# Attention, layer 0: softmax denominators from running sums of e, the other half of the keys' work in full float32

### What does this kernel compute?

```python
def layer0(x, wq, wk, wv, gamma):         # x: (4, 256, 64, 64), n = 4096, D = 32
    xf = x.reshape(b, c, n)
    q, k, v = wq @ xf, wk @ xf, wv @ xf   # 32, 32 and 256 rows
    attn = softmax(einsum('bdi,bdj->bij', q, k), axis=-1)
    return gamma * einsum('bcj,bij->bci', v, attn) + x

def layer1(x, wf, bf, wg, bg, wh, bh, wv, bv, gamma):
    f, g, h = wf @ xf + bf, wg @ xf + bg, wh @ xf + bh      # 32 rows each
    attn = softmax(einsum('bcq,bck->bqk', f, g), axis=-1)
    return gamma * (wv @ einsum('bck,bqk->bcq', h, attn) + bv) + x
```

### Which lines change?

The second exp of the row tiles is gone: row tiles now give maxima alone. GpSimd adds each e tile to a running sum of its block (total), TensorE multiplies that by a column of ones at the block's end (count_l), and VectorE takes the reciprocal; the factor is thus made at the end of each block, no longer in its middle. In own blocks e is split by ScalarE (hi) and VectorE (lo), by GpSimd no longer. In the other blocks e is not split: four tiles at a time are multiplied in full float32, 64 columns wide, even and odd keys into different halves of the bank. The e tiles have rings of 4 (own) and 8 (other), the split ones of 5. In the opening two blocks are projected first, ScalarE makes most copies, GpSimd stacks q of the other blocks (the last three during the main loop), four warm-up matmuls replace two, and row tiles 20 to 31 are computed twice.

```diff
--- before
+++ after
-RING = 6
+OWN_RING, OTHER_RING, SPLIT_RING = 4, 8, 5
+GROUP = 4
+LATE = (-1, -1, 0, 0)
 AHEAD, SPLIT_AHEAD = 5, 4
+TOTAL_AHEAD = 2
...
+WARM_FROM, ROW_WARM = 20, 1
+
+Q_STACKS = (20, 70, 134)
...
+def order_of_sums():
+
+    done, count = {}, 0
+    for t, (unit, j) in enumerate(TILES):
+        if unit < NOWN:
+            count += 1
+            done[t] = count
+        elif j % GROUP == GROUP - 1:
+            count += 1
+            for key in range(j - GROUP + 1, j + 1):
+                done[SLOT[unit, key]] = count
+    return done
+
+
+def order_of_totals():
+
+    done, count = {}, 0
+    for t, (unit, j) in enumerate(TILES):
+        if j:
+            count += 1
+            done[t] = count
+            if j == 1:
+                done[SLOT[unit, 0]] = count
+    return done
+
+
+SUMMED, TOTALLED = order_of_sums(), order_of_totals()
...
-        j = 16 if own else 11
-        plan("tensor", SLOT[unit, j], "turn_factor", unit)
-        plan("act", SLOT[unit, j] + 1, "put_factor", unit)
+        last = SLOT[unit, KT - 1]
+        plan("tensor", last + LATE[0], "count_l", unit)
+        plan("dve", last + LATE[1], "factor", unit)
+        plan("tensor", last + LATE[2], "turn_factor", unit)
+        plan("act", last + LATE[3], "put_factor", unit)
...
-SPLITS = ("daacbccccccccccccccccadaccccccccccccccacaccaccabccbdbdccbcacccac"
...
+SPLITS = ("bbbbbbbbbbbbbbbbbbbbbbbbbbbbbbbbbbbbbbbbbbbbbbbbbbbbbbbbbbbbbbbb"
...
+HI, LO = zip(*(WAYS[way if unit < NOWN else "w"] for way, (unit, j) in zip(SPLITS, TILES)))
...
+        p_hi = sb("p_hi", [P, SPLIT_RING, QB], F32R)
+        p_lo = sb("p_lo", [P, SPLIT_RING, QB], F32R)
+        e_own = sb("e_own", [P, OWN_RING, QB])
+        e_other = sb("e_other", [P, OTHER_RING, QB])
...
+            def stack_q(unit):
+
+                cut, done = at(unit), 3 * (unit - NOWN)
+                q = raw[2 * D:STACK, at(unit - NOWN)]
+                eng.wait_ge(qk_hi, 2 * ARRIVAL.index(unit) + 2)
+                eng.tensor_copy(qs[2 * D:3 * D, cut], q).then_inc(q_stacked, 1)
+                eng.wait_ge(q_stacked, done + 1)
+                eng.tensor_tensor(qs[D:2 * D, cut], q, qs[2 * D:3 * D, cut].bitcast(F32), ALU.subtract)\
+                   .then_inc(q_stacked, 1)
+                eng.wait_ge(q_stacked, done + 2)
+                eng.tensor_copy(qs[0:D, cut], qs[2 * D:3 * D, cut].bitcast(F32)).then_inc(q_stacked, 1)
+                eng.wait_ge(q_stacked, done + 3)
...
+            split_xt(0)
+            eng.wait_ge(xt_ok, 1)
+            stack_q(NOWN)
+            for i in range(1, XT_FIRST):
                 split_xt(i)
 
+            def add_to_total(t):
+                unit, j = TILES[t]
+                if j == 0:
+                    return
+                kind, idx = kind_of(unit)
+                eng.wait_ge(exp_ok, t + 1)
+                if j == 1:
+                    if idx:
+                        eng.wait_ge(l_counted[kind], idx)
+                    eng.tensor_tensor(total[:, kind, :], e_of(SLOT[unit, 0]), e_of(t), ALU.add).then_inc(total_ok, 1)
+                else:
+                    eng.wait_ge(total_ok, TOTALLED[SLOT[unit, j - 1]])
+                    eng.tensor_tensor(total[:, kind, :], total[:, kind, :], e_of(t), ALU.add).then_inc(total_ok, 1)
+
+            for t in range(TOTAL_AHEAD):
+                add_to_total(t)
             for t in range(NT):
                 if t % XT_PIECE == 0 and t // XT_PIECE < 16 - XT_FIRST:
                     split_xt(XT_FIRST + t // XT_PIECE)
+                if t in Q_STACKS:
+                    eng.wait_ge(total_ok, sum(j > 0 for unit, j in TILES[:t + TOTAL_AHEAD]))
+                    eng.wait_ge(xt_ok, min(XT_FIRST + t // XT_PIECE + 1, KT // XT_PIECE))
+                    if "pool" in LO[:t]:
+                        eng.wait_ge(lo_ok["pool"], nth(LO, "pool", t - 1))
+                    stack_q(NOWN + 1 + Q_STACKS.index(t))
...
+                if t + TOTAL_AHEAD < NT:
+                    add_to_total(t + TOTAL_AHEAD)
...
-                    before = row_before(k)
-                    if before < ROWS0:
-                        eng.wait_ge(rowsum_ok, before + 1)
-                    else:
-                        eng.wait_ge(rowmax_ok, before + 1)
+                    eng.wait_ge(rowmax_ok, row_before(k) + 1)
                 layer1 = unit >= LAYER1
                 keys, block_at = (ks1, unit - LAYER1) if layer1 else (ks, unit)
+                if NOWN <= unit < NBLK and (s, c) == (0, 0):
+                    eng.wait_ge(q_stacked, 3 * (unit - NOWN + 1))
                 if layer1 and s == 0:
                     eng.wait_ge(fg_ok, fg_steps(max(stacked(c), stacked(block_at))))
+                for _ in range(ROW_WARM if WARM_FROM <= k < FIRST_ROWS else 0):
+                    eng.matmul(row_bank(k), qs[0:STACK, 0:P], keys[0:STACK, at(c)], start=True, stop=True)
...
+            def count_l(unit):
+                kind, idx = kind_of(unit)
+                take_aux(l_step[kind], idx + 1)
+                eng.wait_ge(total_ok, TOTALLED[SLOT[unit, KT - 1]])
+                for s in range(SUB):
+                    mm = eng.matmul(aux[:, 0, s:s + 1], total[:, kind, s * P:(s + 1) * P], ones[:, 0:1],
+                                    start=(s == 0), stop=(s == SUB - 1), skip_group_check=True)
+                mm.then_inc(l_counted[kind], 1)
+
...
-                    if j == 0 and unit > NOWN:
+                    if j % GROUP != GROUP - 1:
+                        return
+                    eng.wait_ge(exp_ok, t + 1)
+                    if j == GROUP - 1 and unit > NOWN:
                         eng.wait_ge(gsum_ok, 2 * (unit - NOWN) - 1)
-                    if HI[t] == "whole":
-                        mm = eng.matmul(acc[:, 0, :], u_st[:, j, :].bitcast(F32), e_t[:, t % RING, :],
-                                        start=(j == 0), stop=(j == KT - 1))
-                    else:
-                        eng.matmul(acc[:, 0, :], u_st[:, j, :], hi, start=(j == 0), stop=False)
-                        mm = eng.matmul(acc[:, 0, :], u_st[:, j, :], lo, start=False, stop=(j == KT - 1))
+                    for key in range(j - GROUP + 1, j + 1):
+                        half = slice(key % 2 * 2 * D, (key % 2 + 1) * 2 * D)
+                        mm = eng.matmul(acc[half, 0, :], u_st[:, key, :], e_of(SLOT[unit, key]),
+                                        start=(key < 2), stop=(key >= KT - 2))
...
-            for _ in range(2):
+            for _ in range(4):
...
-            def rowsum(k):
-                unit, s, c = ROWS[k]
-                kind, _ = kind_of(unit)
-                eng.wait_ge(rowmax_ok, k + 1)
-                eng.activation(row_bank(k), row_bank(k), ACT.Exp, bias=negmax[:, kind, s, c:c + 1],
-                               accum_out=lpart[:, kind, s, c:c + 1]).then_inc(rowsum_ok, 1)
...
             def exps(t):
                 eng.wait_ge(st_psum, t + 1)
-                if t >= RING:
-                    eng.wait_ge(pv_done, t - RING + 1)
-                eng.activation(e_t[:, t % RING, :], st[:, t % 2, :], ACT.Exp).then_inc(exp_ok, 1)
+                own = TILES[t][0] < NOWN
+                if own and NTH[t] >= OWN_RING:
+                    last = OWN_TILES[NTH[t] - OWN_RING]
+                    eng.wait_ge(total_ok, TOTALLED[last])
+                    eng.wait_ge(lo_ok[LO[last]], nth(LO, LO[last], last))
+                if not own and NTH[t] >= OTHER_RING:
+                    last = OTHER_TILES[NTH[t] - OTHER_RING]
+                    eng.wait_ge(total_ok, TOTALLED[last])
+                    eng.wait_ge(pv_done, SUMMED[last])
+                eng.activation(e_of(t), st[:, t % 2, :], ACT.Exp).then_inc(exp_ok, 1)
...
-                eng.wait_ge(wgt_ok[kind], idx + 1)
-                eng.tensor_tensor(wl[:, kind, :, :], wgt[:, kind, :, :], lpart[:, kind, :, :], ALU.mult)\
-                   .then_inc(l_step[kind], 1)
-                eng.wait_ge(l_step[kind], 3 * idx + 1)
-                eng.tensor_reduce(lsum[:, kind, :], wl[:, kind, :, :], AX.X, ALU.add).then_inc(l_step[kind], 1)
-                eng.wait_ge(l_step[kind], 3 * idx + 2)
-                eng.reciprocal(linv[:, kind, :], lsum[:, kind, :]).then_inc(l_step[kind], 1)
+                eng.wait_ge(l_counted[kind], idx + 1)
+                eng.reciprocal(linv[:, kind, :], aux[:, 0, 0:SUB]).then_inc(l_step[kind], 1)
```

More of the change, by code:

```diff
@@ L74 @@
 SLOT = {tile: t for t, tile in enumerate(TILES)}
+def order_of_sums():
[19 more added lines that the diff above has]
+SUMMED, TOTALLED = order_of_sums(), order_of_totals()
+OWN_TILES = [t for t, (unit, j) in enumerate(TILES) if unit < NOWN]
+OTHER_TILES = [t for t, (unit, j) in enumerate(TILES) if unit >= NOWN]
+NTH = {t: n for tiles in (OWN_TILES, OTHER_TILES) for n, t in enumerate(tiles)}
 def groups_of(i):
@@ L150 @@
         if p + 1 < NOWN:
[L151 removed]
+            a, b = (12, 27) if own else (7, 23)
             a = max(a, SKEW - 7) if unit == 0 else a
```

(78 more changed lines are left out.)

95 lines of the change are left out of this document (36 added, 59 removed).

### What does the profiler show before the change?

How to read it: one execution, slowest core, us unless ns; L and a number is a source line. 1 busy time by engine, 2 the same in 40 slices (tenths; PEclk the granted TensorE clock), 3 DMA queues, 4 the chain that set the end, 5 groups by cost and what they waited for, 6 DMA issues and landing times.

```text
span 632.5 us, 7853 instructions; the slowest of 8 cores (629.0 to 632.5 us)
## 1 busy us (share of the span) xinstructions
PE 595.6 (94%) x2546; PEld 401.6 (63%) x2546; DVE 446.0 (71%) x756; ACT 479.0 (76%) x1044; POOL 416.9 (66%) x343
## 2 busy tenths in 40 slices
PE   6999989999989999998999999999979999999896
PEld 3777667677767767775877777687746444444342
DVE  1895888887877778767788777478458747778332
ACT  1997889999889999879989978967658435445561
POOL 3266887985457868776778857675739357447593
PEclk9995999999999999999999999999999799999999
DMA  8910000000000000000000000000000000000001
GB/s 217 310 61 2 0 1 1 1 1 1 0 2 0 2 1 1 1 2 0 1 1 1 0 2 0 1 1 2 0 1 1 1 0 2 17 18 18 17 18 50
DMA packets 5032, 11.87 MB, mean 19 GB/s; under 512 B 800, under 2 KB 1152, under 8 KB 4480
## 3 DMA queue, kind: packets, MB, share of 16 engines
q1 hardware_dynamic: 4992, 11.37, 5.8%
HBM read 9.28 MB, written 2.10 MB: 18 GB/s over the span
## 4 chain that ended last, share of the span: by engine, by line
PE 74%; DVE 11%; ACT 10%; issue 3%; DMA 1%; SPq 0%; ACTq 0%
PE mx L517 12%; PE acc_own L565 8%; PE st L545 8%; PE acc_own L566 8%; PE acc_own L567 8%; PE acc L658 7%; DVE negmax L956 7%; PE acc L580 4%; PE acc L581 4%; ACT mx L798 3%; PE st L634 2%; PE acc_own L634 2%; PE aux L589 2%; ACT e_t L832 1%; DMA x_own<-in_x 1%
## 5 line engine op out<-in xcount | busy, mean ns | idle before, releaser
L455 POOL TENSOR_TENSOR p_lo<-e_t,p_hi 128x512 fp32r<-128x512 f32 x227 | 290.3, 1297 | 124.2 <-DVE p_hi L989 76.8
L956 DVE TENSOR_REDUCE negmax<-mx 128x1 f32<-128x512 f32 x368 | 247.5, 686 | 118.6 <-PE mx L517 117.0
L798 ACT ACTIVATE mx<-mx,negmax 128x512 f32<-128x512 f32 x240 | 160.3, 668 | 39.4 <-DVE negmax L956 36.5
L832 ACT ACTIVATE e_t<-st 128x512 f32<-128x512 f32 x256 | 153.9, 603 | 21.8 <-PE st L545 20.8
L517 PE MATMUL mx<-k_stack,q_stack 96*128 96x512 f32 x368 | 153.2, 434 | 13.8 <-ACT mx L798 9.8
L464 POOL TENSOR_TENSOR s<-e 128x512 f32<-128x512 f32 x64 | 81.8, 1313 | 51.9 <-PE acc L664 51.7
L989 DVE TENSOR_REDUCE p_hi<-e_t 128x512 fp32r<-128x512 f32 x159 | 107.3, 676 | 4.9 <-ACT e_t L832 4.9
L517 PEld LDWEIGHTS mx<-k_stack,q_stack 96*128 96x128 f32 x368 | 70.9, 193 | 61.1 <-ACT mx L798 27.0
L565 PE MATMUL acc_own<-p_hi,xt_hi 128*128 128x512 f32 x256 | 108.3, 423 | 1.0 <-DVE y L1012 1.0
L545 PE MATMUL st<-q_stack,k_stack 98*128 98x512 f32 x256 | 104.9, 411 | 3.3 <-ACT e_t L832 2.7
L566 PE MATMUL acc_own<-p_hi,xt_lo 128*128 128x512 f32 x256 | 102.1, 399 | 0.0
(11 more groups left out here) (128 smaller groups left out, 636.6 us busy)
## 6 DMA issues: line engine op xcount, KB each, us to landing
xt_raw<-in_xt SPq DMA_DIRECT2D x4, 1024.0 KB, 20.0
x_own<-in_x SPq DMA_DIRECT2D x4, 512.0 KB, 11.1
x_oth<-in_x SPq DMA_DIRECT2D x4, 512.0 KB, 11.8
out<-y SPq DMA_DIRECT2D x8, 256.0 KB, 2.5
w_vn_sb<-in_w_vn SPq DMA_DIRECT2D x1, 256.0 KB, 6.0
w_v_sb<-in_w_v SPq DMA_DIRECT2D x1, 256.0 KB, 16.9
w_all_sb<-in_w_all SPq DMA_DIRECT2D x1, 160.0 KB, 3.3
w_fgh_sb<-in_w_fgh SPq DMA_DIRECT2D x1, 96.0 KB, 8.0
```

What stands on the lines that cost most here:

```text
L455: eng.tensor_tensor(p_lo[:, t % RING, :], e_t[:, t % RING, :], p_hi[:, t % RING, :].bitcast(F32), ALU.subtract).then_inc(lo_ok["pool"], 1)
L798: eng.activation(row_bank(k), row_bank(k), ACT.Exp, bias=negmax[:, kind, s, c:c + 1], accum_out=lpart[:, kind, s, c:c + 1]).then_inc(rowsu ...
L832: eng.activation(e_t[:, t % RING, :], st[:, t % 2, :], ACT.Exp).then_inc(exp_ok, 1)
L956: eng.tensor_reduce(negmax[:, maxima_of(unit), s, c:c + 1], row_bank(k), AX.X, ALU.max, negate=True)\
```

### How long did it take before?

| | |
|---|---|
| median of 3 runs | 633.63 us |
| the profiled execution | 634.26 us, span 632.5 us on its slowest core |
| busy, of the span | TensorE 94%, ScalarE 76%, VectorE 71%, GpSimd 66% |
| 80 to 120 us | TensorE busy 38.24 of 40 us |
| 120 to 180 us | TensorE busy 59.67 of 60 us, ScalarE 53.72, VectorE 49.16, GpSimd 40.20 |
| 450 to 632.5 us | TensorE busy 164.82 of 182.5 us |
| first and last sum over u | 114.0 and 491.0 us |
| opening's last row maximum; first transposed maxima on TensorE | 49.55; 53.32 us |
| GpSimd's splits of xt, one 128x512 piece | cast 0.64 us, subtract 1.28 us |
| VectorE subtract p_lo<-e_t,p_hi, alone | 0.688 us |
| VectorE add s<-s in layer 1, GpSimd adding beside it | 1.000 us |

### Faster or slower?

Run time went up by 1.9%.

The changed kernel takes 647.29 us (median) against 635.00 us for the kernel before in the same comparison. The ratio is 1.0189, with a 95% interval of 1.0167 to 1.0211: it is slower, by some 2%, and the interval lies on both sides of 2%. The forecast was 623 us.

A forecast was written before the change was run, and what follows sets the result against it. TensorE was taken to bound layer 0; 633.6 - 6 (opening) - 3 (warm-ups) - 6 (own-only tiles) - 4 (bursts) + 6 (counts) + 4 (late factor) = 625 us. Shrinking loop waits made 623 us likeliest, range 608 to 637 us.

The forecast's parts named there:

- the removed exps bring little in the loop: Layer 0, 120 to 180 us: TensorE is busy all but 1%, so 240 fewer ScalarE exps of 0.668 us end few waits.
- GpSimd trades its subtracts for adds of about the same 1.3 us, at no cost: On GpSimd: 227 subtracts give way to 248 adds at about the same 1.3 us; no cost entered in the sum.
- the own-only tiles give 6 us: In the 20 own-only tiles: TensorE's waits for rows go; GpSimd needs 45 us against 53 us before; gain 6 us.
- the opening gives 6 us, and warm-ups 3 us: Opening: VectorE paces blocks at 3.8 us against 4.6 us, 6 us over 8 blocks; warm-ups shrink low clock and gaps, 3 us.
- the bursts save 4 us: Steady stretch: paired full matmuls take 0.44 us a tile against 0.47 us for two short ones; 4 us over 128 tiles.
- the counts cost 6 us, the late factor 4 us: Given back: count_l's narrow passes, 0.8 us a block, 6 us; TensorE waiting for last add and y, 0.5 us a block, 4 us.
- The other side: GpSimd becomes the limit, adds stretched beside VectorE's subtracts to 1.55 us, 3.1 us a pair; ends near 645 us; slower 0.17.
- the forecast's 2.8 us: TensorE's time for each pair of tiles, set against GpSimd's 2.6 us of adds.

### Why was the prediction wrong?

**The main cause.** The change moves the split of e to VectorE, as a subtract with two inputs from SBUF, and gives GpSimd 248 adds to run beside it. The two hold each other up: the subtract takes 1.27 us where it takes 0.69 to 0.72 us alone, and the add 1.45 us instead of 1.28. VectorE then comes late with the row maxima, for which TensorE waits (7.6 us of 10 us of its marked waits between 110 and 430 us; with the adds left out 2.1 us in all). With 240 of the adds left out the changed kernel took 628.9 us instead of 647.3 us. With all the adds kept, and p_lo made by a copy with one input instead of the subtract, it took 630.5 us. With the adds left out and 0.68 us more work on VectorE for each own tile it took 652.8 us. The Trainium skill, page "SBUF — State Buffer", section "Who interferes with whom", says that a VectorE instruction with two SBUF inputs contends with a GpSimd one that reads SBUF, that the port pair they share is an exclusive lock, and that the order of issue decides who blocks. By that rule, the trace agrees: a subtract that started 0.02 us behind an add took 1.83 us and ended 0.56 us after it, and maxima, and copies made as a maximum over one element, stayed at 0.68 us.

**A second cause, of the three longest waits.** At three places of the loop VectorE has an ordinary copy of 32x512 ahead of a row maximum. Started during one of GpSimd's adds it took 1.39 us instead of 0.42 us, though it has one input, and with the stretched subtract ahead of it TensorE waited 2.2 us each time, 6.6 of the 7.6 us above; with the adds left out it waited 0.69 us. That is 4.5 of the 14.5 us by which the loop is shorter without the adds (320.5 and 306.0 us). The rest are smaller waits, of which the marks show a third and the distances of starts all.

**Step: the removed exps bring little in the loop.** Wrong by some 8 us, and towards a gain: the forecast counted 2 us for waits that shrink inside the loop. With only the 240 second exps taken out, the kernel before went from 635.1 us to 616.6 us: 4.0 us in the opening, 5.2 us in the first 16 own tiles and 10.0 us in the loop of 96 pairs. So this miss hides part of the loss from the adds. The step rested on TensorE's busy time between 120 and 180 us, 59.67 of 60 us. That stretch was a full one, and the next two were less so; the trace before marks 5.5 us of waits for the second exp between 110 and 430 us.

```profile
180.00:240.00 60.00, 57.43 (x236) 43.25 (x235) 47.32 (x81) 56.95 (x137) 42.00 (x33) 0.97 0.00 1
240.00:300.00 60.00, 57.02 (x231) 42.21 (x231) 44.78 (x80) 51.50 (x127) 43.34 (x35) 0.98 0.00 1
PE mx L517 <- ACT mx L798: 5.5, 10, 1.2
```

The rest was hidden by how busy time is counted. Records of 0.40 us that start every 0.235 us overlap, so a wait of 0.1 to 0.2 us leaves no gap in the busy time. In the distances of starts it can be seen: with the second exps taken out the scores took 49.9 us of the loop instead of 55.0 us. The Trainium skill, page "Perfetto Trace Analysis", section "Identifying the Most-Contended Engine", warns of this: headroom on TensorE is to be judged by the rate of useful operations (MFU) and by the busy share of weight loads, not by matmul busy time. By that rule, the profile agrees: weight loads were busy 63% of the span before, with matmuls at 94%.

**Step: GpSimd trades its subtracts for adds of about the same 1.3 us, at no cost.** This is the step that failed with the largest loss: 18.4 us for the adds, 16.8 us of which came back when the subtract beside them read one input. GpSimd's load was read rightly and its neighbour was not. Before, GpSimd's subtracts ran beside VectorE's copies and maxima, one input each, and neither was stretched (1.297 and 0.68 us). After, its adds run beside VectorE's two-input subtracts, and they take 1.45 and 1.27 us. What counts is not which engine has the time but which pairs of instructions overlap. The trace before had this too: four of VectorE's 28 subtracts, started during one of GpSimd's, took 1.27 to 1.50 us instead of 0.69.

**Step: the own-only tiles give 6 us.** The forecast's own figures, 45 us against 53 us, would have made 8 us. The waits for rows did go when only the second exps were taken out (5.2 us for the first 16 tiles). With the whole change these tiles took 1.9 us more. VectorE was busy 19.90 of 20 us there, with two or three maxima and a stretched subtract for each tile; with the one-input copy in its place they took 37.7 us instead of 45.3.

**Step: the opening gives 6 us, and warm-ups 3 us.** The first sum over x came 3.8 us earlier. Leaving out the exps alone gave 4.0 us, so the rest of the new opening gave nothing in sum. The granted clock held at 1.00 between 40 and 50 us (before 0.74), but fell then: it was 0.54 between 50 and 60 us (before 0.50).

**Step: the bursts save 4 us.** The passes were costed rightly (four tiles take 1.71 us of passes against 1.88 us of short pairs), but what stands around a burst was not counted. The starts in the trace of the changed kernel give 0.35 us for each burst, before, in and behind it. With bursts of two instead of four the kernel took 657.5 us instead of 647.3 us; the loop's 24 additional bursts cost 9.9 us, 0.41 us each, with some waits for VectorE in it. So a burst of four costs about 2.1 us against 1.9 us of the short pairs, and the term should have been a loss of some 6 us for 32 bursts (an estimate from these starts). The Trainium skill, page "TensorEngine Tiling (Array Packing)", section "Key Properties", says that changing the tiling mode drains TensorE. By that rule, the trace is in line: half-width bursts have the 0.35 us, groups of full-width float32 matmuls have none. That the drain is what takes it, no run separates.

**Step: the counts cost 6 us, the late factor 4 us.** In the trace the counts' 64 passes of 0.10 us come to the 6 us, 5.0 us of it in the loop. With them left out the kernel took 644.8 us, 2.5 us less, which the interval of that run hardly tells from nothing. The late factor was not tried by itself; TensorE's waits that end with the reciprocal are 1.1 us between 110 and 430 us.

**Not in the sum: the tail.** The stretch of other tiles alone took 5.0 us more, and 5.6 and 6.6 us more in the runs without adds and without counts; in the kernel before without the second exp it did not. Most of it stands behind the scores, 11.4 us instead of 7.8. In the trace ScalarE's exps wait there for a burst to free the ring of 8 tiles (7.7 us in three waits), but with bursts of two they do not, and the tail stays at 53.1 us. So the bursts, the rings or the late factor carry it; which one is open.

**The other side.** The sentence on the strongest way to a slower kernel named the right pair of engines and 645 us. That this is near the measured 647.3 us is luck. It made GpSimd the limit, at 1.55 us an add and 3.1 us for each pair of tiles; but the loop took not the forecast's 2.8 us but 3.25 us a pair already before (312.4 us for 96) and 3.34 us after, so at 3.1 us GpSimd would not have been the limit at all. The adds took 1.45 us and TensorE's wait for them was 0.2 us; VectorE was the one that came late. Its sign that this would happen, a VectorE add of 1.00 us beside GpSimd in layer 1, stood in the trace before and deserved the middle of the forecast. Instead it got a chance of 0.17.

**What is left.** With the one-input copy the loop took 312.2 us, with two adds a block 306.0 us, so some 6 us of the adds' cost there is not the meeting with the subtract. About 3 us of it are the three ordinary copies, stretched to 1.50 us, behind which TensorE waited 1.77 us instead of 0.69; the other 3 us are open. It was offset by the first 16 own tiles, where the copy also no longer meets GpSimd's split of xt (37.7 against 42.1 us). And with the adds left out the changed kernel was still 12.3 us above the kernel before without its second exps (628.9 against 616.6 us): 5.9 us of it in the tail, 3.9 us in the first 16 own tiles, where the subtract met GpSimd's split of xt (0.948 us), and 3.6 us in the loop.

### What carries over to other kernels?

Before work is moved between VectorE and GpSimd, list for each of their instructions how many inputs it reads from SBUF: a two-input one on VectorE beside a reading one on GpSimd can cost nearly their sum, here 1.27 us on average and 1.83 us at worst for one of 0.69 us beside one of 1.28 us. Put VectorE's ordinary copies on the list too: one of 0.42 us, started during an add, took up to 1.50 us, while a copy made as a maximum over one element kept its 0.68 us. Do one part of a large change alone first: the exps taken out without what replaced them were worth 18.5 us, and what replaced them cost 30.7 us (647.3 - 616.6). Read TensorE's room from the distances of starts and over the whole loop: the busy share of 99% in one stretch hid the 10 us that the loop had to give.

### What was not expected of the hardware?

- A subtract on VectorE that starts during a GpSimd add ends 0.55 us (median) after it, with 0.13 us of the add left as with 1.27 us; an add that starts during a subtract is in turn 0.44 us longer (1.73 against 1.29 us, medians).
- A burst of half-width float32 matmuls among whole-width ones costs 0.35 us beside its passes, by the starts of the matmuls around and in it; full-width float32 groups cost nothing beside theirs.
- An ordinary VectorE copy with one input (CAST, 32x512) takes 0.42 us with GpSimd nearly idle, and up to 1.50 us when it starts during a GpSimd add. When it starts first it keeps its 0.42 us, and the GpSimd instruction behind it is the longer one (1.49 to 1.50 us for an add of 1.29).
- 0.68 us more on VectorE for each own tile costs 11.5 us in the loop (317.6 against 306.0 us) and 9.4 us in the first 16 own tiles, with VectorE busy 150.30 us of the 176 us from 124 to 300 us, by this row of the run with two adds a block and longer work on VectorE:

```profile
124.00:300.00 176.00, 170.60 (x712) 114.27 (x710) 150.30 (x246) 95.14 (x173) 9.52 (x9) 0.99 0.00 1
```

An engine at 85% thus set the pace. The likely reason is that its work is called for in one order and that TensorE has two row banks; this was argued and not tried.
